# A transformer layer on eight cores: the end of each feed-forward chunk moved behind the front of the next, with the attention stages of the next pass spread among them

## What was changed

Five things. The last two VectorE operations of a chunk become `emit_back` and are emitted one chunk later, after the front of the next chunk (those of chunk 15 at step 16). The query stages of the next pass are emitted by `att_late`, at the end of a step: the eight projections at steps 4, 6, 8, 10, 12, 14, 15 and 16, the feature stages at 17 and 18, and the denominators at 19 ahead of the last second product; before, the projections came at steps 4 to 18, half of the feature stages at 19, and the rest and the denominators after the loop. The residual add that makes `x2b` goes from GpSimd to VectorE. The final stage treats the second half of the tokens first. The attention products of the next pass wait for that first of the two final halves only (`fin_prev[:1]`).

```diff
@@ -708,7 +708,7 @@
                         start=True, stop=True),
                         waits=[qf_ev[gH], kv_ready, a_ev.get(gH - 2),
                                qf_ev.get(7) if gH <= 1 else None]
-                        + (fin_prev if gH <= 1 else []), inc=True)
+                        + (fin_prev[:1] if gH <= 1 else []), inc=True)
                     a_ev[gH] = p.emit("V", lambda v, bankA=bankA, rslot=rslot, gH=gH: v.tensor_tensor(
                         out=poolB[:, AFM + gH * 256:AFM + (gH + 1) * 256],
                         in0=bankA[:, 0:256], in1=pf(rslot, 256), op=ALU.mult),
@@ -748,7 +748,7 @@
                     n2 = p.emit("S", lambda s_, b1_=b1_: s_.activation(
                         out=poolF[:, LNT + 512:LNT + 1024], in_=b1_[:], func=AF.Identity,
                         scale=stat(S_R), bias=stat(S_NMR)), inc=True)
-                    x2t = p.emit("G", lambda g_, s=s: g_.tensor_tensor(
+                    x2t = p.emit("V", lambda v, s=s: v.tensor_tensor(
                         out=x2b[:, s * 1024:(s + 1) * 1024], in0=pf(LNT, 1024),
                         in1=xbuf[:, s * 1024:(s + 1) * 1024], op=ALU.add),
                         waits=[n2], inc=True)
@@ -786,6 +786,20 @@
                 chain_tok = {}
                 po_hist = {}
                 po_done = None
+                back_p4 = {}
+
+                def emit_back(bpr):
+                    SL = CH[bpr % 2]
+                    y2t = p.emit("V", lambda v, SL=SL: v.scalar_tensor_tensor(
+                        out=pf(SL[3], 512), in0=pf(SL[4], 512), scalar=256.0,
+                        in1=pf(SL[1], 512), op0=ALU.mult, op1=ALU.add),
+                        waits=[back_p4[bpr]], inc=True)
+                    yslot = YQ + (bpr % 4) * 512
+                    yqt = p.emit("V", lambda v, yslot=yslot, SL=SL: v.tensor_scalar(
+                        out=poolB[:, yslot:yslot + 512], in0=pf(SL[3], 512), scalar1=M1,
+                        scalar2=M1, op0=ALU.add, op1=ALU.subtract),
+                        waits=[y2t, po_hist.get(bpr - 4)], inc=True)
+                    chain_tok[bpr] = yqt
                 def emit_po(pr_po):
                     wbuf = w2b0 if pr_po % 2 == 0 else w2b1
                     yslot = YQ + (pr_po % 4) * 512
@@ -811,23 +825,34 @@
                     return pd
 
                 px_next = None
+
+                def att_late(it):
+                    if g8 + 1 >= GB:
+                        return
+                    if it in (4, 6, 8, 10, 12, 14):
+                        att_stage_fns[0]((it - 4) // 2)
+                    elif it in (15, 16):
+                        att_stage_fns[0](it - 9)
+                    elif it in (17, 18):
+                        for gH in range(4 * (it - 17), 4 * (it - 16)):
+                            att_stage_fns[1](gH)
+
                 for it in range(20):
                     if it == 0 and g8 + 1 < GB:
                         prev_xbuf_toks = x2_toks + ln1_ntoks
                         px_next = emit_prologue_x(g8 + 1)
-                    if it >= 4:
-                        po_done = emit_po(it - 4)
                     if g8 + 1 < GB:
                         if it == 3:
                             pre_prologue = emit_prologue(g8 + 1, *px_next)
                             att_n, q_s, qf_s, den_s, rden_s = make_att(
                                 pre_prologue[1], att["rd_tok"])
                             att_stage_fns = (q_s, qf_s, den_s, rden_s)
-                        elif it >= 4 and it % 2 == 0:
-                            att_stage_fns[0]((it - 4) // 2)
                         elif it == 19:
-                            for gH in range(4):
-                                att_stage_fns[1](gH)
+                            att_stage_fns[2]()
+                            att_stage_fns[3]()
+                            att_pre = att_n
+                    if it >= 4:
+                        po_done = emit_po(it - 4)
                     prl = it - 2
                     if 2 <= prl < 16:
                         dst = w2b0 if prl % 2 == 0 else w2b1
@@ -835,6 +860,9 @@
                             out=dst[:], in_=wsc_2[:, prl * 2 * D:(prl + 1) * 2 * D]),
                             waits=[w2_cons[prl % 2]], inc="W%d" % (prl % 2))
                     if it >= 16:
+                        if it == 16:
+                            emit_back(15)
+                        att_late(it)
                         continue
                     pr = it
                     SL_A, SL_B, SL_C, SL_D, SL_E, SL_F = CH[pr % 2]
@@ -912,16 +940,10 @@
                         out=pf(SL_B, 512), in0=pf(SL_C, 512), in1=pf(SL_A, 512),
                         op=ALU.mult),
                         waits=[m4t], inc=True)
-                    y2t = p.emit("V", lambda v, SL_D=SL_D, SL_E=SL_E, SL_B=SL_B: v.scalar_tensor_tensor(
-                        out=pf(SL_D, 512), in0=pf(SL_E, 512), scalar=256.0,
-                        in1=pf(SL_B, 512), op0=ALU.mult, op1=ALU.add),
-                        waits=[p4t], inc=True)
-                    yslot = YQ + (pr % 4) * 512
-                    yqt = p.emit("V", lambda v, yslot=yslot, SL_D=SL_D: v.tensor_scalar(
-                        out=poolB[:, yslot:yslot + 512], in0=pf(SL_D, 512), scalar1=M1,
-                        scalar2=M1, op0=ALU.add, op1=ALU.subtract),
-                        waits=[y2t, po_hist.get(pr - 4)], inc=True)
-                    chain_tok[pr] = yqt
+                    back_p4[pr] = p4t
+                    if pr >= 1:
+                        emit_back(pr - 1)
+                    att_late(it)
 
                 def emit_final(po_done=po_done, g8=g8, b=b):
                     fin_toks = []
@@ -936,7 +958,7 @@
                                 start=False, stop=True),
                                 waits=[po_done] if (s2 == 0 and half == 0) else (),
                                 inc=(s2 == 1 and half == 1))
-                    for s2 in range(2):
+                    for s2 in (1, 0):
                         b0 = psA if s2 == 0 else psC
                         b1_ = psB if s2 == 0 else psD
                         xi2ap = poolF[:, XI2 + s2 * 1024:XI2 + (s2 + 1) * 1024]
@@ -968,12 +990,6 @@
                                 out=yout[b, tok0:tok0 + 128, :], in_=outap),
                             waits=[ot], inc="S%d" % s2)
                     return fin_toks
-                if g8 + 1 < GB:
-                    for gH in range(4, 8):
-                        att_stage_fns[1](gH)
-                    att_stage_fns[2]()
-                    att_stage_fns[3]()
-                    att_pre = att_n
                 pending_final = emit_final
                 prev_xbuf_toks = x2_toks + ln1_ntoks
                 prev_h_ev = [h_ev.get(14), h_ev.get(15)]
```

## What the kernel has to compute

```python
def reference(x, Wq, bq, Wk, bk, Wv, bv, Wo, bo, P, w1, b1, w2, b2):
    x = x + layernorm(attn(layernorm(x)))
    x = x + layernorm(ffn(layernorm(x)))
    return x

def attn(x):
    Q, K, V = heads(x @ Wq.T + bq), heads(x @ Wk.T + bk), heads(x @ Wv.T + bv)
    Qf, Kf = relu(Q * norm @ P.T) + 1e-6, relu(K * norm @ P.T) + 1e-6
    KV = einsum('bhnf,bhnd->bhfd', Kf, V)
    denom = einsum('bhnf,bhf->bhn', Qf, Kf.sum(axis=2)) + 1e-6
    return merge(einsum('bhnf,bhfd->bhnd', Qf, KV) / denom[..., None]) @ Wo.T + bo

def ffn(x):
    h = fix(x @ w1 + b1)              # fix: round to multiples of 1/256
    h = fix(pwlin_gelu(h))            # linear interpolation of GELU between 33 points
    return fix(h @ w2 + b2)
```

## Where the time went without the edit

| | |
|---|---|
| time, median of 3 runs | 9432.95 us (9421.92 to 9436.03) |
| profiled execution, its own time | 9423.97 us |
| its span, slowest core | 9422.0 us (cores 9390.0 to 9422.0) |
| PE busy | 4930.0 us, 52% |
| DVE busy | 2948.3 us, 31% |
| ACT busy | 2797.7 us, 30% |
| POOL busy | 1484.0 us, 16% |
| mean granted TensorE clock, by core | 0.724 to 0.728 |

### Profiler output for the unedited kernel

The page is one execution under the profiler, slowest core; times in us unless marked ns, Lnnn a source line. Parts: engine busy times, 40 slices in busy tenths (PEclk is TensorE's granted clock), DMA queues, the critical chain, the costliest instruction groups (busy, mean ns, idle before and its releaser), DMA issues.

```text
span 9422.0 us, 85699 instructions; the slowest of 8 cores (9390.0 to 9422.0 us)
## 1 busy us (share of the span) xinstructions
PE 4930.0 (52%) x24896; PEld 2630.3 (28%) x24896; DVE 2948.3 (31%) x6612; ACT 2797.7 (30%) x4257; POOL 1484.0 (16%) x1164
## 2 busy tenths in 40 slices
PE   0075555555556555555547555555555655555554
PEld 0033222222223322222223222222222332222222
DVE  1122333333332333333332233333333233333333
ACT  0022333333322333333332233333332233333333
POOL 0000121121210111111110011212121011111111
PEclk9966777777766776777777677777777677777777
DMA  4501111111111111111111011111111011111111
GB/s 142 175 23 41 46 47 45 45 47 45 43 65 36 41 45 45 45 45 47 46 53 39 32 45 45 48 47 49 46 45 67 36 41 45 45 45 45 45 45 41
DMA packets 124922, 475.58 MB, mean 50 GB/s; under 512 B 14614, under 2 KB 14871, under 8 KB 121387
## 3 DMA queue, kind: packets, MB, share of 16 engines
q1 hardware_dynamic: 114092, 419.78, 13.9%
q0 software_dynamic: 10368, 50.34, 1.4%
HBM read 419.72 MB, written 50.33 MB: 50 GB/s over the span
## 4 chain that ended last, share of the span: by engine, by line
DVE 26%; PE 22%; ACT 19%; POOL 15%; issue 10%; DMA 4%; DVEq 2%; ACTq 1%; POOLq 0%; SPq 0%
POOL poolF L911 7%; POOL poolF L903 7%; ACT poolF L896 4%; ACT poolF L900 4%; DVE poolF L915 4%; ACT poolF L230 3%; DVE poolB L920 2%; DVE poolF L892 2%; DVE poolF L884 2%; DVE poolF L888 2%; DVE poolF L217 2%; DMA poolF<-w_d 2%; PE psT L261 2%; DVEq L78 2%; PE psA L425 2%
## 5 line engine op out<-in xcount | busy, mean ns | idle before, releaser
L261 PE MATMUL psT<-idb,poolB 128*128 128x128 bf16 x1536 | 194.3, 307 | 1967.6 <-ACT poolB L763 670.2
L903 POOL TENSOR_TENSOR poolF<-poolF 128x512 f32<-128x512 f32 x512 | 646.9, 1263 | 3170.0 <-ACT poolF L900 3170.0
L896 ACT ACTIVATE poolF<-poolF,cb 128x512 f32<-128x512 f32 x512 | 416.3, 813 | 2106.7 <-DVE poolF L892 2106.3
L915 DVE SCALAR_TENSOR_TENSOR poolF<-poolF 128x512 f32<-128x512 f32 x512 | 354.6, 693 | 2159.8 <-POOL poolF L911 2159.8
L863 PE MATMUL psF<-lnf,w1sb 128*128 128x256 bf16 x3584 | 537.4, 315 | 376.1 <-ACT poolF L879 376.1
L799 PE MATMUL psA<-w2b,poolB 128*128 128x512 bf16 x1024 | 445.1, 435 | 533.2 <-DVE poolB L920 532.3
L261 PEld LDWEIGHTS psT<-idb,poolB 128*128 128x128 bf16 x1536 | 149.8, 139 | 2027.3 <-issue 2027.3
L911 POOL TENSOR_TENSOR poolF<-poolF 128x512 f32<-128x512 f32 x512 | 647.2, 1264 | 75.0 <-POOL poolF L903 2.3
L751 POOL TENSOR_TENSOR x2b<-poolF,xbuf 128x1024 f32<-128x1024 f32 x64 | 149.6, 2337 | 2727.5 <-ACT poolF L748 2727.5
L863 PE MATMUL psE<-lnf,w1sb 128*128 128x256 bf16 x3584 | 499.7, 300 | 94.7 <-ACT poolF L879 94.3
L863 PEld LDWEIGHTS psF<-lnf,w1sb 128*128 128x128 bf16 x3584 | 388.0, 112 | 542.8 <-issue 452.3
(11 more groups left out here) (166 smaller groups left out, 8069.3 us busy)
## 6 DMA issues: line engine op xcount, KB each, us to landing
w2b<-wsc SPq DMA_DIRECT2D x512, 512.0 KB, 3.5
yout<-poolF SPq DMA_DIRECT2D x64, 512.0 KB, 2.6
xbuf<-xin SPq DMA_DIRECT2D x48, 512.0 KB, 3.7
xbuf<-xin POOLq DMA_DIRECT2D x48, 512.0 KB, 4.9
poolF<-w_d SPq DMA_DIRECT2D x32, 512.0 KB, 3.8
poolF<-w_d SPq DMA_DIRECT2D x8, 2048.0 KB
wsc<-poolB SPq DMA_DIRECT2D x32, 256.0 KB, 2.2
x2b<-xin SPq DMA_DIRECT2D x16, 512.0 KB, 3.8
```

The lines of the kernel that those rows point to most:

```text
L261: ttok = p.emit("T", lambda tt, src_slot=src_slot, dc=dc: tt.transpose(psT[:, dc * 128:(dc + 1) * 128], in_=poolB[:, src_slot + dc * 128:s ...
L896: y0t = p.emit("S", lambda s_, SL_E=SL_E, SL_D=SL_D: s_.activation(out=pf(SL_E, 512), in_=pf(SL_D, 512), func=AF.Gelu, scale=cb[:, CB_1:CB ...
L903: dtk = p.emit("G", lambda g_, SL_A=SL_A, SL_F=SL_F, SL_E=SL_E: g_.tensor_tensor(out=pf(SL_A, 512), in0=pf(SL_F, 512), in1=pf(SL_E, 512), ...
L915: y2t = p.emit("V", lambda v, SL_D=SL_D, SL_E=SL_E, SL_B=SL_B: v.scalar_tensor_tensor(out=pf(SL_D, 512), in0=pf(SL_E, 512), scalar=256.0, ...
```

## A guess before measuring

The prediction took VectorE's order of operations, not work, to bound the feed-forward stage. Savings of 1248 us from overlapped chunks and 70 us from the residual add, less 256 us, made 1062 us: 8370 us, range 8130 to 8760.

## Measured

The edit saved 9.9% of the run time.

| | before | after |
|---|---|---|
| time, median | 9435.47 us (9421.92 to 9455.72, 8 runs) | 8504.32 us (8491.01 to 8525.04, 8 runs) |
| ratio | | 0.9015, 95% interval 0.9003 to 0.9027 |
| span of the slowest core | 9422.0 us | 8502.1 us |
| DVE busy | 2948.3 us | 3393.0 us |
| POOL busy | 1484.0 us | 1346.7 us |

The change saves 931 us.

A forecast was written before the change was run, and what follows sets the result against it.

The forecast's parts named there:

- order and not work as the bound: Feed-forward stage: VectorE stands 4.12 us for GpSimd's product before starting the next chunk, so chunks take 7.8 us each.
- The loop that remains: Feed-forward chunk after the deferral: 4.7 us of front operations, Gelus and PSUM copies, plus 0.5 us of waits, 5.2 us.
- The loss at the ends of a pass: Feed-forward stage: 0.68 clock at its start and feature steps after its last chunk cost 8 us a pass, 256 us.
- Fifteen gaps at 2.6 us: Feed-forward stage: fifteen overlapped chunks in each of 32 passes save 2.6 us each, 1248 us.
- The residual add: Two adds on each pass's path, 2.34 us on GpSimd against 1.23 us on VectorE: 70 us saved.
- The earlier release of the final stage: Final stage: saves nothing, because VectorE finishes both final halves before the attention products anyway.
- The way to the other side: Denser feed-forward stage runs at the low clock: 9 us a chunk, 580 us more, about 10000 us; slower 0.03.

## Afterwards

### Why the prediction was right in direction and size, and where its sum was wrong

**The main cause.** The kernel fell from 9435 to 8504 us mainly because the last two VectorE operations of a chunk no longer stand, in VectorE's order, between GpSimd's product and the front of the next chunk. With only that moved in the kernel before, the time was 8586 us, 92% of the whole gain (9.03 of 9.85%), and a pass of 16 chunks took 107.1 us instead of 132.1. In the changed kernel VectorE's wait for the product ahead of these two operations fell from 2160 to 90 us in all. That point of the prediction, order and not work as the bound, held.

**The loop that remains.** The prediction put it at 5.2 us a chunk: 4.7 us of front operations, Gelus and copies, plus 0.5. This is the step that failed. It took the front operations at the 0.43 us that they run alone, and took the overlap with GpSimd as free. The steady chunk measured 6.18 us (7.85 before). The first rounding mostly starts while GpSimd's product of the chunk before runs, and then it did not finish before it: of the 512 first roundings on the slowest core 410 began during a GpSimd operation, 408 of them were stretched, and each of these ended 0.28 us after GpSimd's (0.279 to 0.287); the other two began in its last 0.03 us. So a loop that no semaphore draws goes through GpSimd: end of the product, 0.28 us, two roundings, two Gelus, the difference, the product again, 6.16 us in the timeline. Two more kernels showed that this sets the pace. With the first rounding reading PSUM, it took 0.69 us undisturbed, the next rounding was the one held (277 of 512), and the kernel took 8357 us though the operation itself was longer. With GpSimd's difference over half of the columns the steady chunk lost 0.53 us, and the kernel took 8246 us. The loop that the prediction did draw was sized nearly right: from first rounding to first rounding two chunks took 5.88 and 6.43 us, and without the 0.64 and 0.92 us by which the rounding was stretched they would have taken 5.24 and 5.51 us (an estimate from these rows).

The Trainium skill states this in "SBUF — State Buffer", section "Who interferes with whom": VectorE's second pair of SBUF ports is GpSimd's only one, and an operation of VectorE that uses both pairs and one of GpSimd block each other fully. By that rule, the traces agree for the float32 roundings from SBUF to SBUF (held until 0.28 us after GpSimd's end), and the rounding with a PSUM input wasn't held. But the hold is a little shorter here than the whole instruction: a rounding that began only at GpSimd's end would end 0.43 us after it, not 0.28. "VectorE: DVE Perf Modes" of the Trainium skill, section "Mode 2×_2P", says that this mode needs its operands in SBUF; the 0.43 us from SBUF against 0.69 us from PSUM for 512 columns agree. The Trainium skill's section on the ports, "Who interferes with whom", also lets operations with two SBUF inputs collide with GpSimd's reads; the two of that kind in a chunk never ran beside GpSimd here, so no run shows it.

**The loss at the ends of a pass.** The prediction took off 8 us a pass, 256 us, for the low clock at the start and the last chunk's tail. That term was wrong too. In the stretch with a clock of 0.68 the first two chunks went from 8.99 to 6.14 and from 7.78 to 6.05 us: they gained 2.85 and 1.73 us, no less than a steady one with 1.67. From chunk 15 to the final stage a pass took 20.59 us after 21.40. Only the gap in which the next pass's tokens are normalized and transposed gave little, 13.46 to 12.74 us. Fifteen gaps at 2.6 us less 8 us were to give 31 us a pass; they gave 25.1. The two errors had opposite signs: the loop's alone would have put the sum some 450 us too high (480 chunks at 2.6 instead of 1.67 us), and the 256 us taken off without need hid most of that. That the forecast saving of 1062 us came so near the measured 931 us was in part luck.

**The residual add.** Predicted at 70 us. With the add put back on GpSimd the kernel took 8552 us, 48 us more, and 2.5 us more a pass in the stretch where it lies, 81 us over 32 passes. Right: the term lies between the two.

**The earlier release of the final stage.** Predicted to save nothing: from the first final operation to the end of the attention products a pass took 30.17 us before and 30.19 after. Right; VectorE still runs both final halves ahead of the attention products.

**The way to the other side.** The prediction's way to a slower kernel was a dense stage that runs at the low clock. In the steady stretch the granted clock was 0.92 after 0.93, TensorE busy 40.8 of 55 us. It did not happen.

What the spreading of the query and feature stages and the new order of the final stage brought was not measured alone. The kernel before with the deferral alone (8586 us) and the changed kernel with the add put back (8552 us) differ by 34 us, no more than the runs of either scatter (8554 to 8600, 8540 to 8583).

### What to carry to other kernels

When an engine's in-order queue holds the end of one item in front of the start of the next, move the end behind the next start: here that alone made the 7.8 us chunk 6.2 us. Before the new pace is forecast, look for operations that will run side by side for the first time and may hold each other up: here a float32 rounding of VectorE from SBUF to SBUF, 0.43 us alone, ended only 0.28 us after the GpSimd product during which it began, and the same rounding out of PSUM, 0.69 us, was not held. After the change, compare mean durations of unchanged instructions: one that grew from 427 to 1068 ns is a wait in disguise.

### What the runs showed of the hardware

The hold between VectorE and GpSimd works both ways, and the wait lies inside the instruction's own duration, not in the idle time before it. Most often in the kernel after GpSimd's product was ahead, and the first rounding (L912) was stretched. In 42 of the 512 chunks VectorE was ahead, by 0.06 to 0.12 us, and GpSimd's product (L939) was stretched, to 1.43 to 1.49 us; here by 0.06 us, with the second rounding (L916) behind it:

```profile
5143.31 0.43 DVE L912 TENSOR_SCALAR poolF<-poolF 128x512 f32<-128x512 f32 x1 [3.84 <-ACT poolF L907]
5143.37 1.48 POOL L939 TENSOR_TENSOR poolF<-poolF 128x512 f32<-128x512 f32 x1
5143.84 1.29 DVE L916 TENSOR_SCALAR poolF<-poolF 128x512 f32<-128x512 f32 x1
```

The first rounding keeps its 0.43 us, the product takes 1.48 us instead of 1.27, and the second rounding then waits for it and ends at 5145.13, 0.28 us after the product's 5144.85. So a trace whose waits are put down to semaphores shows no wait here at all: in the chain of work that ended last in the kernel after, L912 is the largest line, and GpSimd, which was 15% of the chain before, is 1%:

```profile
DVE 32%; PE 25%; ACT 24%; issue 10%; DMA 5%; DVEq 2%; POOL 1%; ACTq 1%; SPq 0%; POOLq 0%
DVE poolF L912 6%; ACT poolF L230 4%; ACT poolF L907 3%; ACT poolF L902 3%; DVE poolF L916 3%; DVE poolF L920 3%; ACT poolF L924 3%; ACT poolF L928 3%; DVE poolF L217 2%; DVE poolF L793 2%; PE psT L261 2%; DMA poolF<-w_d 2%; DVE poolF L935 2%; PE psA L425 2%; PE psB L425 2%
```

Yet with half of GpSimd's difference left out the kernel took 258 us less.
